# A graph attention kernel: its edge lists built with a two-step border count, beside the first node phase

### What is the reference?

```python
# x (3125, 64); src, dst (103125,): the edges, sorted by dst, self loops among them
def _gatv2(x, src, dst, Wl, bl, Wr, br, att, bias):
    n = x.shape[0]; h, c = att.shape
    xl = (x @ Wl + bl).reshape(n, h, c)
    xr = (x @ Wr + br).reshape(n, h, c)
    e = leaky_relu(xl[src] + xr[dst], 0.2)
    s = einsum('ehc,hc->eh', e, att)
    m = segment_max(s, dst, num_segments=n)
    a = exp(s - m[dst])
    alpha = a / segment_sum(a, dst, num_segments=n)[dst]
    out = segment_sum(alpha[:, :, None] * xl[src], dst, num_segments=n)
    return out.reshape(n, h * c) + bias
# the layer adds a second self loop per node; layers 0 to 2: 4 heads of 64, layer 3: 1 head of 64
h = lrelu(_gatv2(x, src, dst, l0...)); ...; h = lrelu(_gatv2(h, src, dst, l3...)) + x
# one graph: (h - mean) / sqrt(var + 1e-5) * ln_w + ln_b, added to x, then a row layernorm
```

### Which lines change?

- The edges below each border are counted in two steps: the last word of each of 125 rows of 825 destinations tells how many rows lie wholly below a border; for each of the 24 borders the one row that holds it is gathered and counted.
- The scratch of the lists is laid out apart from the regions of the inputs and of the later lists; vectors, weights and `x` of layer 0 are loaded before the lists, and the clearing of `acc` is split around the count.
- Keys are stored as soon as the destinations are there; the source rows are gathered after them. The three key arrays become one window of 130 words per tile.
- ScalarE no longer waits for `lists_ready`; ahead of its first write to the table area it waits for the stores out of the scratch. The penalties are computed between blocks 6 and 14 of VectorE's node phase, and GpSimd waits for the lists after its node phase.

The diff, cut to its core (the declarations of semaphores and `LIST0 = 6` are left out):

```diff
         ps_o = ctx.enter_context(nc.psum_tensor("ps_o", [P, 2, 512], F32))
-        assert 2 * AREA + 4 * FMAX + 8 * NB * HMAX <= 2 * CT * WROW
-        spare = ring[:, 2 * AREA:]
+        WIN = NC * (P + 2)
+        SPARE = 2 * AREA + P
+        assert SPARE + 4 * FMAX + 8 * NB * HMAX + 2 * (NT + 1) <= 2 * CT * WROW and AREA + NB * P + WIN <= SPARE
+        spare = ring[:, SPARE:]
         weights = spare[:, 0:4 * FMAX].rearrange("p (k f) -> p k f", k=2)
         small = spare[:, 4 * FMAX:4 * FMAX + 8 * NB * HMAX].rearrange("p (k n) -> p k n", k=8)
...
         TP = TG * P
-        dst_l, dst_f, junk = prep(0, EROW, I32), prep(EROW, EROW), prep(2 * EROW, EROW)
-        PR = 3 * EROW
-        dst_r, src_r = prep(PR, TP, I32), prep(PR + TP, TP, I32)
-        loc_w, valid, key_w, src_w = (prep(PR + k * TP, TP) for k in (2, 3, 4, 5))
-        loc_bf = ring[:, PR + 6 * TP:PR + 6 * TP + TP // 2].bitcast(BF16)
-        o = PR + 7 * TP
+        dst_r, src_r = prep(0, TP, I32), prep(TP, TP, I32)
+        loc_w, valid, key_w, src_w = (prep(k * TP, TP) for k in (2, 3, 4, 5))
+        loc_bf = ring[:, 6 * TP:6 * TP + TP // 2].bitcast(BF16)
+        o = 6 * TP + TP // 2
         ge, ged = prep(o, TG * (NB - 1)), prep(o + TG * (NB - 1), TG * (NB - 1))
         o += 2 * TG * (NB - 1)
...
         o += 3 * TG
         blk_i, run_i = prep(o, TG, I32), prep(o + TG, TG, I32)
-        key_t = [ring[:, k * NC * P:(k + 1) * NC * P].rearrange("p (c e) -> p c e", c=NC) for k in range(3)]
-        o = 3 * NC * P
+        o += 2 * TG
+        row_end, row_endf = prep(o, 1, I32), prep(o + 1, 1)
+        full, full_i, part, count = prep(o + 2, 1), prep(o + 3, 1, I32), prep(o + 4, 1), prep(o + 5, 1)
+        edge_col, ends, diag = prep(o + 6, 1), prep(o + 7, NB - 1), prep(o + 7 + NB - 1, NB - 1)
+        assert o + 7 + 2 * (NB - 1) <= AREA
+        o = AREA + NB * P
+        edge_row, edge_lt = prep(o, EROW, I32), prep(o + EROW, EROW)
+        window = ring[:, o:o + WIN].rearrange("p (c e) -> p c e", c=NC)
+        o = SPARE + 4 * FMAX + 8 * NB * HMAX
         first_key, last_key = ring[0:1, o:o + NT + 1], ring[0:1, o + NT + 1:o + 2 * (NT + 1)]
-        o += 2 * (NT + 1)
-        joined, cont = ring[0:1, o:o + NT], ring[0:1, o + NT:o + 2 * NT + 1]
+        row_room = weighted[0:1, :, :, :].rearrange("o a t f -> o (a t f)")
+        joined, cont = row_room[:, 0:NT], row_room[:, NT:2 * NT + 1]
         pen_parts = [(pen, c0, min(4, NC - c0)) for pen in (pen_f, pen_b) for c0 in range(0, NC, 4)]
...
         @block.sync
         def _(sp):
-            sp.dma_start(dst_l[0:EDIV, :], dst.rearrange("(p e) -> p e", p=EDIV)).then_inc(dst_in, 16)
+            with nc.allow_non_contiguous_dma(reason="the last word of a row"):
+                sp.dma_start(row_end[0:EDIV, :], dst.rearrange("(p e) -> p e", p=EDIV)[:, EROW - 1:EROW]).then_inc(dst_in, 16)
             full = E // P * P
             n_pad = 0
...
                 sp.dma_start(flat[E:E + NPAD].rearrange("(r e) -> r e", r=1), pads[0:1, k, :]).then_inc(padded, 16)
             for a in (0, (TG * P + 1) * P):
-                sp.dma_start(key_d[a:a + P].rearrange("(r e) -> r e", r=1), fpad[0:1, :]).then_inc(stored, 16)
-
-            with nc.allow_non_contiguous_dma(reason="one word per tile, once"):
-                sp.wait_ge(keys_ready, 1)
-                sp.dma_start(key_d[P:(TG * P + 1) * P].rearrange("(g p e) -> p g e", p=P, e=P),
-                             key_w.rearrange("p (g e) -> p g e", g=TG)).then_inc(stored, 16)
-                for g in range(TG):
-                    r = min(P, NT - g * P)
-                    sp.dma_start(loc_d[g * P:g * P + r, :], loc_bf[0:r, g * P:(g + 1) * P]).then_inc(stored, 16)
-                sp.dma_start(loc_d[NT:NT + 2 * GT, :], loc_bf[0:2 * GT, 0:P]).then_inc(stored, 16)
-                sp.dma_start(blk_d.rearrange("(g p) -> p g", p=P), blk_i).then_inc(stored, 16)
-                sp.wait_ge(stored, (5 + TG) * 16)
-                sp.wait_ge(prep_taken, 1)
-                sp.dma_start(block_row[:, 1:NT + 1], blk_d[0:NT].rearrange("(o t) -> o t", o=1)).then_inc(keys_in, 16)
-                sp.dma_start(block_bytes[:, :].rearrange("o (t q) -> o t q", q=1),
-                             blk_d[0:NT].bitcast(U8).rearrange("(o t q) -> o t q", o=1, q=4)[:, :, 0:1]).then_inc(keys_in, 16)
-
-                for j, s in enumerate((0, -1, 1)):
-                    view = key_d[P + s:P + s + NT * P].rearrange("(c t e) -> t c e", t=CT, e=P)
-                    sp.dma_start(key_t[j][0:CT, :, :], view).then_inc(keys_in, 16)
-
-                sp.dma_start(first_key, key_d[P:(NT + 2) * P].rearrange("(o t e) -> o t e", o=1, e=P)[:, :, 0]).then_inc(keys_in, 16)
-                sp.dma_start(last_key, key_d[0:(NT + 1) * P].rearrange("(o t e) -> o t e", o=1, e=P)[:, :, P - 1]).then_inc(keys_in, 16)
-
-            sp.wait_ge(x_room, 1)
-            sp.dma_start(x_place[:, 0:NB - 1, :], x[0:(NB - 1) * P, :].rearrange("(b p) f -> p b f", p=P)).then_inc(x_in, 16)
-            sp.dma_start(x_place[0:LASTN, NB - 1, :], x[(NB - 1) * P:N, :]).then_inc(x_in, 16)
+                sp.dma_start(key_d[a:a + P].rearrange("(r e) -> r e", r=1), fpad[0:1, :]).then_inc(key_stored, 16)
             def load_vectors(l):
...
             sp.wait_ge(att_room, 1)
             load_vectors(0)
+            load_weights(0)
+            sp.wait_ge(x_room, 1)
+            sp.dma_start(x_place[:, 0:NB - 1, :], x[0:(NB - 1) * P, :].rearrange("(b p) f -> p b f", p=P)).then_inc(x_in, 16)
+            sp.dma_start(x_place[0:LASTN, NB - 1, :], x[(NB - 1) * P:N, :]).then_inc(x_in, 16)
+
+            with nc.allow_non_contiguous_dma(reason="one word per tile, once"):
+                sp.wait_ge(key_ready, 1)
+                sp.dma_start(key_d[P:(TG * P + 1) * P].rearrange("(g p e) -> p g e", p=P, e=P),
+                             key_w.rearrange("p (g e) -> p g e", g=TG)).then_inc(key_stored, 16)
+                sp.dma_start(blk_d.rearrange("(g p) -> p g", p=P), blk_i).then_inc(blk_stored, 16)
+                sp.wait_ge(key_stored, 3 * 16)
+
+                around = bass.AP(key_d.tensor, P - 1, [[P, CT], [CT * P, NC], [1, P + 2]])
+                sp.dma_start(window[0:CT, :, :], around).then_inc(keys_in, 16)
+                sp.dma_start(first_key, key_d[P:(NT + 2) * P].rearrange("(o t e) -> o t e", o=1, e=P)[:, :, 0]).then_inc(keys_in, 16)
+                sp.dma_start(last_key, key_d[0:(NT + 1) * P].rearrange("(o t e) -> o t e", o=1, e=P)[:, :, P - 1]).then_inc(keys_in, 16)
+                sp.wait_ge(keys_ready, 1)
+                for g in range(TG):
+                    r = min(P, NT - g * P)
+                    sp.dma_start(loc_d[g * P:g * P + r, :], loc_bf[0:r, g * P:(g + 1) * P]).then_inc(stored, 16)
+                sp.dma_start(loc_d[NT:NT + 2 * GT, :], loc_bf[0:2 * GT, 0:P]).then_inc(stored, 16)
+                sp.wait_ge(blk_stored, 16)
+                sp.dma_start(block_row[:, 1:NT + 1], blk_d[0:NT].rearrange("(o t) -> o t", o=1)).then_inc(keys_in, 16)
+                sp.dma_start(block_bytes[:, :].rearrange("o (t q) -> o t q", q=1),
+                             blk_d[0:NT].bitcast(U8).rearrange("(o t q) -> o t q", o=1, q=4)[:, :, 0:1]).then_inc(keys_in, 16)
+                sp.wait_ge(stored, 16 * (TG + 1))
+
             for l in range(NL):
-                load_weights(l)
+                if l > 0:
+                    load_weights(l)
                 for q in range(MG):
                     b0, b1 = STARTS[q], STARTS[q + 1]
...
+            pool.wait_ge(edge_rows, 1)
+            pool.indirect_dma_start(edge_row[0:NB - 1, :], None, dst.rearrange("(p e) -> p e", p=EDIV),
+                                    bass.IndirectOffsetOnAxis(ap=full_i[0:NB - 1, 0:1], axis=0)).then_inc(edge_rows_in, 16)
             pool.wait_ge(padded, 16 * (4 + 2 * (E % P > 0)))
             pool.wait_ge(runs_ready, 1)
             for g in range(TG):
-                for a, r in ((dst_d, dst_r), (src_d, src_r)):
-                    pool.indirect_dma_start(r[:, g * P:(g + 1) * P], None, a[:, :],
-                                            bass.IndirectOffsetOnAxis(ap=run_i[:, g:g + 1], axis=0)).then_inc(rows_in, 16)
+                pool.indirect_dma_start(dst_r[:, g * P:(g + 1) * P], None, dst_d[:, :],
+                                        bass.IndirectOffsetOnAxis(ap=run_i[:, g:g + 1], axis=0)).then_inc(rows_in, 16)
+            for g in range(TG):
+                pool.indirect_dma_start(src_r[:, g * P:(g + 1) * P], None, src_d[:, :],
+                                        bass.IndirectOffsetOnAxis(ap=run_i[:, g:g + 1], axis=0)).then_inc(src_rows_in, 16)
             def gather(l, c, first):
...
             for l in range(NL):
+                node_phase(l)
                 if l == 0:
                     pool.wait_ge(lists_ready, 1)
-                node_phase(l)
                 pool.wait_ge(table_out, 16 * MG * (l + 1))
                 pool.wait_ge(q_kept, l + 1)
...
```

(127 more changed lines are left out.)

### What does the profiler show before the change?

How to read it: one execution, slowest core, us unless ns; L and a number is a source line. 1 busy time by engine, 2 the same in 40 slices (tenths; PEclk the granted TensorE clock), 3 DMA queues, 4 the chain that set the end, 5 groups by cost and what they waited for, 6 DMA issues and landing times.

```text
span 5016.3 us, 138858 instructions
## 1 busy us (share of the span) xinstructions
PE 4452.4 (89%) x43507; PEld 3476.4 (69%) x43507; DVE 3523.3 (70%) x8462; ACT 1357.6 (27%) x4424; POOL 3496.1 (70%) x3783
## 2 busy tenths in 40 slices
PE   0699999999889999999987999999996788788884
PEld 0278888888547888888845888888874666676763
DVE  5458888888767888888875888888887355555556
ACT  0323333333233333333323333333322121111110
POOL 1577777777577777777757777777765777777771
PEclk9999999999889999999989999999996677767675
DMA  2144444444224444444414444444432333333331
GB/s 39 49 130 134 133 133 131 131 131 133 80 83 133 134 133 133 131 131 130 131 54 113 133 133 131 132 133 131 131 98 64 79 82 81 82 80 82 81 81 36
DMA packets 255998, 539.06 MB, mean 107 GB/s; under 512 B 77470, under 2 KB 108404, under 8 KB 255314
## 3 DMA queue, kind: packets, MB, share of 16 engines
q0 software_dynamic: 146880, 389.63, 29.2%
q1 hardware_dynamic: 108466, 140.55, 9.8%
HBM read 516.78 MB, written 13.98 MB: 106 GB/s over the span
## 4 chain that ended last, share of the span: by engine, by line
PE 74%; DMA 7%; DVE 7%; POOL 6%; issue 4%; SPq 1%; ACT 0%; DVEq 0%; POOLq 0%; ACTq 0%
PE ps_o L838 28%; PE ps_z L790 18%; PE ps_z L784 14%; PE ps_s L804 8%; DMA ring<-table,src_e 7%; POOL ring L559 6%; PE ps_m L818 1%; PE ps_s L808 1%; PE ps_o L887 1%; DVE acc L1191 1%; DVE ring L1272 1%; DVE ring L1271 1%; DVE ps_z L1269 1%; DVE ps_z L1265 1%; DVE ring L933 0%
## 5 line engine op out<-in xcount | busy, mean ns | idle before, releaser
L559 POOL DMA_INDIRECT ring<-table,src_e x3328 | 3185.3, 957 | 1067.6 <-issue 669.4
L838 PE MATMUL ps_o<-weighted,oh 128*128 128x264 f32 (+1 forms) x6656 | 2112.7, 404 | 44.6 <-DVE acc L1191 41.9
L1191 DVE TENSOR_TENSOR acc<-acc,ps_o 128x264 f32 (+1 forms) x3328 | 1241.9, 373 | 1052.2 <-PE ps_o L838 997.3
L790 PE MATMUL ps_z<-oht,xr_part 128*128 128x128 bf16 x17472 | 1653.0, 228 | 0.4
L657 ACT ACTIVATE relu_z<-ps_z 128x512 f32<-128x512 f32 x1456 | 866.5, 595 | 2724.6 <-PE ps_z L790 2690.1
L784 PE MATMUL ps_z<-ident,ring 128*128 128x128 f32 x5824 | 1315.0, 296 | 254.7 <-DMA ring<-table,src_e 253.2
L790 PEld LDWEIGHTS ps_z<-oht,xr_part 128*128 x17472 | 1360.1, 103 | 76.7 <-issue 2.7
L784 PEld LDWEIGHTS ps_z<-ident,ring 128*128 128x128 f32 x5824 | 825.6, 153 | 625.6 <-DMA ring<-table,src_e 283.0
L838 PEld LDWEIGHTS ps_o<-weighted,oh 128*128 128x128 f32 x6656 | 1122.5, 212 | 117.2 <-DVE acc L1191 97.9
L1174 DVE TENSOR_TENSOR weighted<-ring,ps_p 128x1024 f32<-128x1024 f32 (+1 forms) x784 | 793.4, 1012 | 0.2 <-issue 0.2
L1164 DVE TENSOR_TENSOR oh<-ps_p,loc_e 128x512 f32<-128x512 f32 x832 | 567.5, 682 | 40.7 <-ACT max_e L677 34.1
(11 more groups left out here) (229 smaller groups left out, 2323.9 us busy)
## 6 DMA issues: line engine op xcount, KB each, us to landing
locbc<-loc_rows SPq DMA_DIRECT2D x417, 256.0 KB
ring<-table,src_e POOLq DMA_INDIRECT x3328
ring<-table SPq DMA_DIRECT2D x3, 3250.0 KB, 13.3
table<-ring SPq DMA_DIRECT2D x36, 260.0 KB, 2.3
ring<-table SPq DMA_DIRECT2D x1, 1650.0 KB, 8.0
table<-ring SPq DMA_DIRECT2D x12, 132.0 KB, 2.0
acc<-in_x SPq DMA_DIRECT2D x2, 768.0 KB
ring<-key_rows SPq DMA_DIRECT2D x3, 416.0 KB
```

Source lines behind the costliest of these rows:

```text
L559: pool.indirect_dma_start(rows(l, x2, t, 1)[:, 0, :], None, table[l][:, :], bass.IndirectOffsetOnAxis(ap=src_e[:, local(l, c, CT, t):local ...
L790: ins = pe.matmul(zk[q], xr_parts[r][q][:, bass.ds(blk, 1), :].rearrange("p b f -> p (b f)"), oht[:, g // 2 % 2, (g % 2 * GT + k) * P:(g % ...
L838: pe.matmul(ps_o[:, k % 2, 0:WS[l]], oh[:, g % 2, k, :], weighted[:, g % 2, k, 0:WS[l]], start=True, stop=True).then_inc(summed, 1)
L1191: dve.tensor_tensor(a, a, ps_o[:, t % 2, 0:WS[l]], ALU.add).then_inc(flushed, 1)
```

### What were the times without the change?

| | before |
|---|---|
| median of 3 runs | 5019.18 us (5017.93 to 5019.24) |
| the profiled execution: its own time / its span | 5018.06 us / 5016.3 us |
| mean granted TensorE clock, as a share of full speed | 0.907 |
| busy: TensorE / VectorE / ScalarE / GpSimd | 4452.4 / 3523.3 / 1357.6 / 3496.1 us |
| first table gather of layer 0 starts | 233.63 us |

### Faster or slower?

New time over old: 0.9796, so faster.

The changed kernel takes 4915.74 us (median of 8 runs, 4911.07 to 4922.12), the old one beside it 5019.21 us (median of 8): a ratio of 0.9796, 95% interval 0.9785 to 0.9807, or 103.5 us less (2.0%; the interval reaches from 1.9 to 2.2%).

What follows compares the result with a forecast made beforehand. The prediction took a serial chain on one core up to the first table gather as what the change shortens, with 4,780 us of edge work unchanged after it. 5,019 less about 96 gave 4,923 us, range 4,908 to 4,942.

Steps and rivals of the forecast that it cites:

- The main cause: Up to the first table gather: one serial chain on one core, whose cuts count in full; edge work after it stays 4,780 us.
- The count: Block borders on VectorE: 41 us of compare and reduce become an estimated 9; gathers start near 20 us instead of 56.79.
- the rival that the count would lie beside input loads and bias work: Said before the run with the old count: it lies beside other work, costing less than 15 us; no chance given.
- Inputs and GpSimd's bias work: Before the node phase: x and weights have landed, only GpSimd's 13 us follow its gathers; TensorE may start near 51 us.
- The list arithmetic: Some 14 us moved into the node phase, where VectorE is busy 28.89 of 79 us, so hidden.
- the sum: Whole kernel: 5,019 us less about 96.
- The stores of the local rows: ScalarE holds its writes until these land, behind two word-by-word key loads: first product about 61 us, against 156.
- The keys: Fourteen gathers keep their 19 us, destination key arithmetic runs while source rows come: keys ready near 41 us.
- The rival of a lower clock: Shifted edge work gets TensorE clock 0.885 instead of 0.907, adding 119 us: 5,042 us; any slower result had chance 0.02.

### Why was the prediction right, point by point?

**The main cause.** The forecast said that everything ahead of the first table gather is one serial chain, that all behind it keeps its length, and that the time falls by what the chain loses. That is what happened: the first gather starts 103.5 us earlier (233.63 to 130.12 us), the medians differ by 103.5 us, and the 4,783 us behind it differ by 1.1. That the two differences agree to a tenth is chance, for the work behind the gather varied between 4,780 and 4,788 us over the profiled executions of all the kernels run. The gain has two halves. With the old order put back behind the keys (key store behind the source rows, late inputs, lists ahead of the node phase) and only the count, the gathers' order and the single key window left new, the kernel took 4968.99 us: 48.9 less than the old kernel. The other 54.6 us are the order: inputs and bias work stand ahead of or beside the lists, and nothing waits for the penalties any more until GpSimd's node phase is done. A small piece of them, which the forecast didn't name, is ScalarE's table load of 1.28 us, which stood behind TensorE's first transpose (at 154.68 us) and now stands at 0.78.

**The count (right).** The forecast took 41 us of compares and reductions as wholly on the path and put the gathers near 20 us instead of 56.79; they start at 17.06. With the one-step count put back alone the kernel took 4952.33 us, 35.8 of the 103.5 lost, against the rival that the count would lie beside input loads and bias work and cost less than 15. The 35.8 isn't the count's shift alone: the first product came 33.5 us later, and the node phase took 5.8 us longer.

**Inputs and GpSimd's bias work (right, the start near 51 us in part by luck).** The forecast let GpSimd's 13 us of bias work follow its gathers and TensorE start behind it, near 51 us; TensorE transposes the first block at 51.48. But the bias work had ended at 49.27, since the gathers started 3 us earlier than forecast; what TensorE did until 51.48 was to transpose the keys, which came 6 us later than forecast. With the inputs loaded late the start fell back to 79.9 us and 27.7 us were lost. With the lists ahead of the node phase on all engines it fell back to 89.4 and 39.9 were lost; when GpSimd and ScalarE didn't wait for them, only 17.4. These prices don't add up (27.7 and 39.9 make 67.6, 13.0 more than the 54.6 of both orders together): in either run the same 13 us of bias work stand ahead of TensorE's start (66.81 to 79.80 us, 76.21 to 89.20).

**The list arithmetic (right).** It was to be hidden in the node phase. VectorE works 14.3 us more there (43.21 against 28.89), and the phase takes 77.44 us against 77.34. One reading of the old profile was wrong and didn't enter the sum: the bias work was called the bulk of the 28.51 us of "issue", but it is 13.0 of them (141.06 to 154.05). Ahead of it the vectors' load waited for the list arithmetic, 14 us, and `x`, which the forecast named in the chain, had landed by 125.68:

```profile
122.46 3.61 DVE L989 TENSOR_TENSOR pen_f<-ring 32x3328 bf16<-32x3328 f32 x1 [31.80 <-DMA ring<-key_rows]
...
136.38 0.17 DVE L1009 COPY chunk_cont<-ring 1x26 f32<-1x26 f32 x1
```

**The stores of the local rows (mis-sized).** The forecast held ScalarE's first write to the table area behind these stores and put the first product at "about 61 us". It came at 52.68, 8 us earlier; that is about the miss of the sum, 103.5 instead of 96. The keys of the destinations were stored at 32.7 us, while the source rows still came, so both word-by-word key loads had left SyncE's queue at 47.5 us, just as the keys were ready (46.8). The stores were issued from 47.53 and ScalarE was free to write at 55.41, when its product was done. The mechanism itself is real: with the old count put back, ScalarE stood 10.56 us until these stores had landed, 8 us longer than its product took.

**The keys (the wrong step, of little weight).** They were to be ready near 41 us and were so at 46.8, because the source rows landed 10.97 us after their last issue instead of 2.90: the forecast let the gathers "keep their length, 19 us" as in the old kernel, where no store stood beside them; from the first issue to the last landing they took 28.9, for the two last gathers now landed together with a store of single words issued ahead of them (next section but one). By an estimate from these times the stall costs some 2 us: TensorE starts at 51.5, and GpSimd's bias work would have held it until 49.3 anyway. No run took the stall away alone.

**The rival of a lower clock** did not come: the granted TensorE clock behind the first gather is 0.91 of full speed, 0.90 before, and 1.00 ahead of it in both.

### What carries over to other kernels?

A setup that runs before all else is a serial chain, and its pieces count in full; ask of each wait in it which result it really needs, and at which point. Here VectorE had 48 us to spare in the node phase, and moving 14 us of list arithmetic there cost nothing. But the larger part came from what stood behind the lists without needing them: input loads and another engine's 13 us of preparation. Prices of single undos overlap when they push the same later work back; one run with the whole order undone gives the sum.

### What did the runs show of the hardware that was not expected?

A store of single words held up the landing of gathers that were issued behind it. The changed kernel stores 896 block words of 4 bytes at 33.11 us; the store landed 12.5 us later, near 45.6. Two of the seven source gathers were issued behind it, at 33.73 and 34.98, and landed at 45.6 and 45.95, 11.9 and 10.97 us after their issue, where the median of the seven is 3.0. First the changed kernel, then the run with the old count put back (us from issue to landing of the seven gathers):

```profile
DMA to landing us min/median/max: 2.5/3.0/11.9
```

```profile
DMA to landing us min/median/max: 2.5/2.9/4.7
```

With the old count put back, all seven gathers were issued ahead of the stores, and the last landed after 4.7 us, although the stores of the keys and of the block words followed it by 0.7 and 1.2 us. With the key loads moved away it was 10.51 us; with both stores later than the gathers, 3.18. The store of the keys is not what the rows waited for to the end: it had landed by 35.79 us, when the key loads that wait for it were issued. So the landing times point to the block words' store, though no run moved it alone. The store itself landed after 8.3 us where no gather stood beside it. Nor were the DMA engines busy all that time: in the run with the key loads moved away, store and gathers landed between 44.6 and 45.6 us, and from 40 to 45 us the engines moved next to nothing:

```profile
DMA packets 2, 0.00 MB, mean 0 GB/s; under 512 B 2, under 2 KB 2, under 8 KB 2
```

The Trainium skill, page "DMA: Bandwidth & Descriptors", section "Rules for kernel authors", says that a non-contiguous last dimension becomes one descriptor per element. The trace agrees: with the store of the 896 words alone under way (44.3 to 52 us of the run with only the count, the gathers' order and the single key window new), there were 912 packets, all small.

```profile
DMA packets 912, 0.00 MB, mean 0 GB/s; under 512 B 912, under 2 KB 912, under 8 KB 912
```

What a load of single words costs SyncE differs from case to case. The pair of 833-word loads was in issue for 6.59 and 4.95 us in the old kernel and for 0.80 and 10.48 in the changed one, but for 0.82 and 2.38 where it was issued after the block words' store had landed and ahead of any other such load. That it depends on what is still in flight fits these three, and was not tested by itself.
